# The bias mask of all pairs on GpSimd, none on TensorE, with a norm and a stack load moved

**Trace summary.** How to read it: one execution, slowest core, us unless ns; L and a number is a source line. 1 busy time by engine, 2 the same in 40 slices (tenths; PEclk the granted TensorE clock), 3 DMA queues, 4 the chain that set the end, 5 groups by cost and what they waited for, 6 DMA issues and landing times.

```text
span 1062.1 us, 21887 instructions
## 1 busy us (share of the span) xinstructions
PE 966.9 (91%) x7753; PEld 672.2 (63%) x7840; DVE 660.5 (62%) x1594; ACT 674.3 (63%) x1554; POOL 397.4 (37%) x651
## 2 busy tenths in 40 slices
PE   8687999898998999999999999998998969999888
PEld 6444657566666576566657576575576646757667
DVE  6687662837846748656863767748548755564651
ACT  4475575774776757666674756758847758475661
POOL 7501040202502951763120341725652067473501
PEclk9999999999999999999999999999999999999989
DMA  6887425123261654845616148676665686635510
GB/s 185 189 232 177 109 81 119 42 75 85 65 160 41 142 172 144 223 170 183 139 60 159 43 133 217 201 188 196 152 227 182 167 251 148 234 120 181 179 38 21
DMA packets 91535, 154.78 MB, mean 146 GB/s; under 512 B 13020, under 2 KB 50268, under 8 KB 87588
## 3 DMA queue, kind: packets, MB, share of 16 engines
q1 hardware_dynamic: 87316, 147.57, 49.7%
q0 software_dynamic: 1968, 3.97, 1.6%
q10 hardware_dynamic: 2144, 1.84, 0.5%
HBM read 134.47 MB, written 18.88 MB: 144 GB/s over the span
## 4 chain that ended last, share of the span: by engine, by line
PE 63%; DVE 12%; issue 7%; ACT 5%; POOL 5%; DMA 3%; SPq 3%; another core or an unknown queue 1%; ACTq 0%; DVEq 0%; POOLq 0%
PE bank L1631 13%; PE bank L1646 13%; PE bank L1760 10%; PE bank L1775 6%; PE bank L1736 4%; PE bank L1587 4%; DVE bias L1435 3%; SPq L761 2%; PE bank L1617 2%; DVE mrow L1425 2%; PE bank L1601 2%; PE bank L1551 2%; DVE pT L1444 1%; PE bank L1740 1%
## 5 line engine op out<-in xcount | busy, mean ns | idle before, releaser
L1066 ACT ACTIVATE bias<-bias,mrow 128x512 f32<-128x512 f32 x256 | 184.0, 719 | 178.5 <-DVE mrow L1435 177.0
L1435 DVE CUSTOM_DVE_ANT_0 bias<-bank,bias 128x512 f32<-128x512 f32 x256 | 175.2, 687 | 193.1 <-PE bank L1736 77.3
L1063 ACT ACTIVATE prob<-bank,mrow 128x128 f32<-128x128 f32 (+3 forms) x256 | 133.4, 526 | 147.7 <-DVE mrow L1425 146.4
L1026 POOL TENSOR_TENSOR bias<-bias,negmask 128x256 f32<-128x256 f32 x280 | 183.0, 685 | 91.2 <-DMA bias<-in_fside_Bx16xSxS 88.1
L1760 PE MATMUL bank<-ident,bias 128*128 128x128 f32 x1024 | 155.6, 275 | 29.7 <-ACT pT L1075 21.7
L1760 PEld LDWEIGHTS bank<-ident,bias 128*128 128x128 f32 x1024 | 123.6, 142 | 89.6 <-ACT bias L1066 36.4
L1425 DVE TENSOR_REDUCE mrow<-bank 128x1 f32<-128x512 f32 (+3 forms) x176 | 111.6, 637 | 97.4 <-PE bank L1743 96.6
L1631 PE MATMUL bank<-hT,w 128*128 128x512 f32 x352 | 165.1, 599 | 0.0
L1646 PE MATMUL bank<-w,gT 128*128 128x256 f32 x704 | 159.2, 381 | 0.0
L993 POOL TENSOR_TENSOR norm_rows_t<-norm_rows_t,minus_half 128x4 f32<-128x4 f32 x23 | 23.9, 1037 | 350.2 <-DVE norm_rows_t L1289 350.2
L1444 DVE COPY pT<-bank 128x512 f32<-128x512 f32 (+1 forms) x216 | 143.6, 665 | 10.7 <-PE bank L1760 10.3
(11 more groups left out here) (181 smaller groups left out, 1201.4 us busy)
## 6 DMA issues: line engine op xcount, KB each, us to landing
bias<-in_fside_Bx16xSxS SPq DMA_DIRECT2D x128, 512.0 KB, 4.6
w<-in_L_cond_W SPq DMA_DIRECT2D x16, 1024.0 KB, 5.4
qs<-q_parts SPq DMA_DIRECT2D x30, 384.0 KB, 8.4
ks<-k_parts SPq DMA_DIRECT2D x30, 384.0 KB, 10.3
q_parts<-parts SPq DMA_DIRECT2D x80, 128.0 KB
k_parts<-parts SPq DMA_DIRECT2D x48, 128.0 KB
w<-in_L_cond_Wi SPq DMA_DIRECT2D x4, 1024.0 KB, 4.9
w<-in_L_cond_Wo SPq DMA_DIRECT2D x4, 1024.0 KB, 5.6
```

The costliest lines, as they stand in the source:

```text
L1026: pool.tensor_tensor(b_n, b_n, negmask[:, t, keys], ALU.add).then_inc(masked, 1)
L1063: act.activation(prob_of(U), score_bank[g % 2][:, i * n:(i + 1) * n], ACT.Exp, bias=mrow[:, U % ROW_RING:U % ROW_RING + 1], accum_out=rsum ...
L1066: act.activation(prob_of(U), prob_of(U), ACT.Exp, scale=-1.0, bias=mrow[:, U % ROW_RING:U % ROW_RING + 1], accum_out=rsum[:, U % ROW_RING: ...
L1435: v.tensor_tensor_reduce(out=prob_of(U), in0=score_bank[g % 2][:], in1=prob_of(U), scale=-1.0, scalar=3e38, op0=ALU.add, op1=ALU.min, accu ...
```

**Old kernel.**

| what | value |
|---|---|
| time, median of 3 runs | 1064.02 us (1063.18 to 1065.09) |
| the profiled execution's own time | 1063.94 us |
| its span | 1062.1 us |
| TensorE (PE) busy | 966.9 us, 91% of the span |
| VectorE (DVE) busy | 660.5 us, 62% |
| ScalarE (ACT) busy | 674.3 us, 63% |
| GpSimd (POOL) busy | 397.4 us, 37% |
| chain that ended last, by engine | PE 63%, DVE 12%, issue 7%, ACT 5%, POOL 5%, DMA 3%, SPq 3% |
| memory traffic | 134.47 MB read, 18.88 MB written, mean 144 GB/s |

**Reference program.**

```python
q = (x @ Wq + bq).reshape(B, S, N_HEAD, HEAD_DIM).transpose(0, 2, 1, 3)
k = (x @ Wk + bk).reshape(B, S, N_HEAD, HEAD_DIM).transpose(0, 2, 1, 3)
...
scores = jnp.einsum('bhqd,bhkd->bhqk', q / math.sqrt(HEAD_DIM), k)
scores = scores + attention_bias            # (4, 16, 512, 512) float32
scores = jnp.where(src_mask, -jnp.inf, scores.astype(jnp.float32))
probs = jax.nn.softmax(scores, axis=-1).astype(v.dtype)
ctx = jnp.einsum('bhqk,bhkd->bhqd', probs, v)
```

**Modification.** All entries of `ON_PE` become false, so GpSimd adds the mask to all 128 pairs and TensorE issues no mask product. A norm (of sequence 2, ahead of its layer-0 attention) moves from tick 8 to tick 24 of the first attention. The load of the first half of the last attention's stacks moves from 26 to 21 ticks ahead of that attention.

```diff
-STACKS_AT = [(-2, 11), (-22, 6), (-27, 6), (-29, 8), (-28, 5), (-23, 7), (-26, -2), (-26, 0)]
+STACKS_AT = [(-2, 11), (-22, 6), (-27, 6), (-29, 8), (-28, 5), (-23, 7), (-26, -2), (-21, 0)]
 BESIDE = [
-    [(2, norm(0), 1), (8, qkv0, 1, (0, 1, 2, 3, 4, 6)), (8, norm(0), 2)],
+    [(2, norm(0), 1), (8, qkv0, 1, (0, 1, 2, 3, 4, 6)), (24, norm(0), 2)],
...
-ON_PE = mask_sides()
+ON_PE = [False for _ in mask_sides()]
 POOL_PAIRS = [n + 1 - sum(ON_PE[:n + 1]) for n in range(len(ON_PE))]
```

**Outcome.** The edit cost 0.81% of the run time.

The changed kernel took 1074.41 us (median of 4 runs, 1072.33 to 1075.34), the kernel before beside it 1064.55 us. The ratio is 1.0081 with a 95% interval of 1.0051 to 1.0110: slower by about 9 us. The ratio is estimated from the single runs and is not exactly the quotient of the two medians (1.0093). The forecast was 1070 us with a range of 1056 to 1083 and a chance of 0.62 for slower.

A forecast was written before the change was run, and what follows sets the result against it. In the biased attentions four engines run side by side, none idle long, TensorE fullest on average, with GpSimd setting the pace in some stretches after the change. Sum: 1064 - 10 + 4 + 5 + 7 = 1070 us, range 1056 to 1083.

The forecast's parts named there:

- TensorE's products: Biased attentions: removing 116 mask products frees 24 us of TensorE's queue, of which 10 us come off the path.
- GpSimd's traffic slows VectorE: Norm steps beside mask pairs: two take 1.54 us, not 0.87; some 15 overlaps give 10 us, 5 on the path.
- GpSimd as pace setter in four stretches: Four stretches like 800 to 820 us, where added masks make GpSimd the fullest engine: 4 us lost.
- some seven meetings of 1 us in its queue: GpSimd's in-order queue: roots and residual adds wait up to 2.93 us for mask pairs, or mask pairs behind adds; 7 us.
- The work itself: Mask additions newly on GpSimd: 58 pairs at 2.93 us for four pieces, 170 us.
- The saturation: 800 to 820 us: 5.5 added pairs plus GpSimd's earlier 5.01 us make 21.1 us of work in 20.
- The two moves: The moved norm and stack load only shift traffic and VectorE work: 0 us.
- The masks' own terms: Mask change without the moves: -10 for TensorE's products, +4 GpSimd's pace, +5 slowed VectorE, +7 queue meetings.
- The rival: TensorE limits most biased attentions, GpSimd stays ahead, two thirds of 24 us come off, 4 us given back: 1052 us; faster 0.24.

**Why the prediction was right, and where its sum was off.**

**What happened.** The kernel became 0.81% slower (9 us) because GpSimd, one in-order queue, was filled with 155 us more work. Four unread additions in the place of each moved mask pair were enough to cost 19 us (1069.8 us against 1050.5 us with nothing there). Of these, 14 us, with an error of 5, are the queue alone: the same queue time with hardly any data took 1064.9 us. The other 5 us, with an error of 4, are traffic that holds VectorE up. Against this stand 11.5 us that TensorE gained, and 1 us, inside its error, by the two moves as measured alone. The pairs' own wait for their mask adds 2 us with an error of 4, which the runs don't resolve from nothing.

**TensorE's products: forecast 10 us off the path of 24 us in its queue.** Right. With the mask of these 58 pairs left out altogether the kernel took 1050.5 us, 11.5 us less than with the moves alone (1061.9 us), with an error of 5.

**GpSimd's traffic slows VectorE: forecast 10 us of busy time, 5 of them on the path.** Right in kind and size. With unread large additions in the masks' place VectorE was busy 673.2 us, with nothing 660.0, with small operations 653.9, and with the real masks 676.8 where it had been 660.5; the price in time was 5 us, known to about 4. Single steps were slowed more than was assumed, two of them together to 3.74 us and not 1.54 us. And not only these steps grew: of the 16.3 us about half lies in other instructions, such as the copy that widens the reciprocals of the sums (2.3 us more) and the subtraction that makes the parts of q and k (2.5 us more).

**GpSimd as pace setter in four stretches, 4 us, and some seven meetings of 1 us in its queue, 7 us.** The sum of 11 us is near what was measured, 14 us for the queue with small fillers and 16 us with the 2 us for the masks' own lateness, with an error of 5; the two parts were not measured apart. The count "seven meetings at 1 us" was wrong in shape, and its upper limit of one mask pair, 2.93 us, did not hold. In the first biased attention one meeting with 13.3 us of residual additions made VectorE wait 8.02 us where its longest wait there had been 3.36 us, and the clock stood at its lower level for 13.7 us and not 3.4 us, 7.7 of them after TensorE had resumed. With the 12 pairs of that attention back on TensorE the kernel took 1068.7 us, 5 us less with an error of 4. Inverse roots were held for 4.72 and 3.96 us, and 7.71 us with the small fillers. In one of these places GpSimd was not working but idle, 7.09 us, until the bias of the pair at the head of its queue had arrived; this wait was not in the sum. The work itself was over-counted, at 170 us and measured at 155, since an undisturbed mask pair takes 2.56 us and not 2.93. The saturation was seen rightly: 21.1 us of work in 20 us was forecast for 800 to 820 us, and GpSimd was busy 18.63 and 19.45 us in the two windows from there.

**The two moves: forecast 0.** Not shown wrong by the moves alone (1061.9 us, ratio 0.9990, interval 0.9962 to 1.0017). But without them the change took 1079.5 us (1.0135), and with them 1074.4 us (1.0081), which makes them worth 5.7 us within an error of about 4. The masks' own terms summed to 6 us forecast; without the moves they measured 14.4 us, with an error of 3. So the forecast of 1070 us came within 4 us of the result in part by luck, since the moves, put at nothing, hid some of it. The moved norm has a visible effect before any mask is added: the unit at tick 16 of the first attention starts 5 us earlier. Which of the two moves brings how much was not run.

**The rival** (TensorE the limit, GpSimd always ahead within four units, 1052 us) had its premise half right: the kernel did reach 1050.5 us, but only with GpSimd given nothing to do for the 58 pairs. Its second half fell, as GpSimd was not ahead.

**Open.** What makes up the queue's 14 us is read from one trace of the kernel with small fillers only: waits of VectorE for the other pairs' masks grew by 21.7 us, and one inverse root made it wait 5.12 us. Much of that waiting overlaps with other waits, and how much each is worth in time was not run; nor was a filler that doesn't wait for the pair's bias. The pairs' own wait may be worth more than 2 us in the first biased attention: from tick 36 to tick 56 its units lose 7.2 us with the real masks, but 2.1 us with the unread large additions (one trace each); where the rest of that difference is made good isn't known. How much the long stay at the lower clock cost by itself wasn't separated from the stall that led to it. An estimate from the rows: products ran for some 6 of the 7.7 us behind the stall, and a group of 32 took 1.93 us there and 1.08 us at the higher level, so it is at most 3 us.

**What to carry to other kernels.**

An engine at 37% looks like free room, but if it works in order for several consumers, count the longest block in its queue against the look-ahead of the work you add, not its mean load: here a block of 13.3 us stood against four units of look-ahead, and VectorE stood idle for 8.02 us. Count too what the added work waits for before it starts, since all that stands behind it waits as well. Unread filler in the place of the moved work, once in large and once in small operations, splits the price of a full queue from that of its traffic. And to know what a removal is worth, remove it with nothing in its place, even if the output is then not the reference's: here it showed that 11.5 us were there to be had and were outspent.

**What was unexpected of the hardware.**

A VectorE step on 128x256 that reads two tiles on chip took 0.48 us alone and 3.35 us where GpSimd issued a mask load and then did four back-to-back additions of 0.67 us each. It can lose its turn several times in a row, where a single blocked turn would have cost 0.67 us. The kernel before has a case too: a step that began at 607.13 us, during the first of a run of additions, took 1.81 us and ended 0.3 us after the third. It is booked as busy time, so the profile's waits don't show it; only a busy time that grew by 13 us without work did. VectorE's instruction that reads one operand from the score bank and one from on-chip memory (L1435) kept its mean over the two kernels (687 and 686 ns), and so did the statistics of the norms (414 ns in both). Powers on a tile of 128x4 hold GpSimd for 1.01 us each, as long as one and a half additions of 128x256, and VectorE was busy for no longer with 116 more of them (653.9 us against 660.0).
